# Compact strided keys, split projections, grouped value products and tile-wise ends in a two-layer transformer kernel

**Profiler page.** How to read it: one execution, slowest core, us unless ns; L and a number is a source line. 1 busy time by engine, 2 the same in 40 slices (tenths; PEclk the granted TensorE clock), 3 DMA queues, 4 the chain that set the end, 5 groups by cost and what they waited for, 6 DMA issues and landing times.

```text
span 170.8 us, 3077 instructions; the slowest of 8 cores (165.9 to 170.8 us)
## 1 busy us (share of the span) xinstructions
PE 153.9 (90%) x1086; PEld 129.0 (76%) x1086; DVE 102.9 (60%) x348; ACT 83.7 (49%) x171; POOL 43.4 (25%) x54
## 2 busy tenths in 40 slices
PE   2829999399999999979996989999999999999982
PEld 1528998287899999979874977878777787877741
DVE  0486249995465477887653887666575748475020
ACT  2116457143423834325915395566565754565740
POOL 7132052502359720380412152030210020000000
PEclk9999999879999999999978699999999999999998
DMA  4999910000000000000010005000003000000001
GB/s 121 240 321 274 338 50 6 0 0 0 2 4 0 0 0 4 0 0 2 4 46 0 0 19 132 9 0 0 4 4 77 4 0 0 0 4 0 0 0 65
DMA packets 3107, 7.39 MB, mean 43 GB/s; under 512 B 522, under 2 KB 1044, under 8 KB 2964
## 3 DMA queue, kind: packets, MB, share of 16 engines
q1 hardware_dynamic: 2640, 6.51, 13.2%
q10 hardware_dynamic: 452, 0.68, 1.2%
HBM read 5.75 MB, written 0.26 MB: 35 GB/s over the span
## 4 chain that ended last, share of the span: by engine, by line
PE 77%; DVE 13%; DMA 3%; issue 2%; ACT 2%; POOL 1%; DVEq 0%
PE banks L922 75%; DMA x_tok<-x_dram 3%; DVE junk L867 2%; DVE xn L678 1%; DVE gt L731 1%; PE banks L1113 1%; PE banks L930 1%; ACT experts L419 1%; DVE zs L743 1%; DVE actT L793 1%; DVE gt L722 1%; DVE ln L672 1%; DVE xst L678 1%; POOL ln L555 1%; DVE x_tok L904 0%
## 5 line engine op out<-in xcount | busy, mean ns | idle before, releaser
L867 DVE CUSTOM_DVE_ANT_0 junk<-banks,mask 128x384 f32<-128x384 f32 x64 | 32.7, 554 | 10.3 <-PE banks L922 9.7
L922 PE MATMUL banks<-xh,W1s 128*128 128x384 f32 (+1 forms) x128 | 35.6, 353 | 3.1 <-DVE actT L793 2.9
L487 ACT ACTIVATE sil<-banks,pack 128x384 f32<-128x384 f32 (+1 forms) x32 | 16.6, 526 | 24.3 <-PE banks L922 24.3
L922 PEld LDWEIGHTS banks<-xh,W1s 128*128 128x128 f32 x128 | 25.4, 214 | 3.9 <-issue 3.3
L419 ACT ACTIVATE experts<-banks 128x512 f32<-128x512 f32 x32 | 19.0, 598 | 18.6 <-PE banks L922 18.6
L793 DVE SCALAR_TENSOR_TENSOR actT<-banks,pack,sil 128x384 f32<-128x384 f32 (+1 forms) x32 | 17.2, 548 | 10.2 <-ACT sil L487 10.0
L922 PE MATMUL banks<-xl,W1s 128*128 128x384 f32 (+1 forms) x64 | 21.7, 339 | 0.0
L922 PE MATMUL banks<-experts,actT 128*128 128x128 f32 x160 | 20.4, 275 | 0.0
L922 PEld LDWEIGHTS banks<-experts,actT 128*128 128x128 f32 x160 | 19.6, 192 | 0.7
L922 PE MATMUL banks<-experts,vaug 128*32 128x128 f32 (+1 forms) x256 | 15.4, 335 | 0.3 <-ACT experts L419 0.2
L780 DVE SCALAR_TENSOR_TENSOR x_tok<-banks,w,x_tok 128x128 f32<-128x128 f32 x40 | 11.8, 345 | 5.4 <-PE banks L922 4.8
(11 more groups left out here) (187 smaller groups left out, 249.8 us busy)
## 6 DMA issues: line engine op xcount, KB each, us to landing
experts<-experts_dram SPq DMA_DIRECT2D x8, 384.0 KB, 13.6
pack<-pack_dram SPq DMA_DIRECT2D x1, 1028.0 KB, 16.2
W1s<-ks SPq DMA_DIRECT2D x8, 80.0 KB, 2.1
pack<-pack_dram SPq DMA_DIRECT2D x1, 594.5 KB, 10.1
rcount<-rcount_dram ACTq DMA_DIRECT2D x1, 320.0 KB, 10.5
kz<-ks SPq DMA_DIRECT2D x4, 80.0 KB, 2.1
x_tok<-x_dram ACTq DMA_DIRECT2D x1, 256.0 KB, 5.8
x_tok<-x_dram SPq DMA_DIRECT2D x1, 256.0 KB, 5.6
```

The source lines that it names most:

```text
L487: S.activation(sil[:, u % 2, 0:n], bank[2 * (u % 2)][:, 0:n], ACT.Silu, bias=b1[:, j, e:e + 1]).then_inc(sil_ready, 1)
L867: V.tensor_tensor_reduce(junk[:, 2 * (n % 2) + m, :].rearrange("p (k n) -> p k n", k=3), scores[:, :, m * P:(m + 1) * P], mask1[:, tile, : ...
L922: return pe.matmul(o, l, r_, start=first, stop=last, **k)
```

**Starting point.**

| what | value |
|---|---|
| time, median of 3 runs | 172.59 us (172.58 to 172.86) |
| span of the profiled execution, slowest core | 170.8 us (cores 165.9 to 170.8) |
| PE busy | 153.9 us, 90% |
| DVE busy | 102.9 us, 60% |
| ACT busy | 83.7 us, 49% |
| chain that ended last | PE 77%, DVE 13%, DMA 3% |
| exponential of 128x512 on ACT, mean of one | 598 ns |

**Computes.**

```python
xn = layernorm(x)                                   # x: (4, 1024, 128)
Q, K, z = xn @ WQ.T, xn @ WK.T, cumsum(xn) / counts
fwd = (Q @ V_b) * cumsum(K @ W_b)                   # inv and tri alike
x = x + (fwd @ U_b.T + ...) / counts @ WO.T + sum_over_top2(score * (silu(a) * g) @ W2)   # a, g = xn @ W1 + b1
xn = layernorm(x)
q, k, v = split(xn @ c_attn_w + c_attn_b)           # 16 heads of 8
# per block of 64 queries: keys are every 4th token of all (causal mask) and the 64 of the own block (causal mask)
w = softmax(q @ concat(k[3::4], k_block).T / sqrt(8) + mask)
x = x + (w @ concat(v[3::4], v_block)) @ c_proj_w + c_proj_b + real(ifft(fft(xn) @ w_freq)) + bias
```

**Patch.** The first three token tiles are transferred alone and the rest follow on the same queue. Own strided keys get packed columns behind the others (`KC`), and their mask, now by blocks of 64, is written into spare rows of these columns; the strided keys of the own block are masked there and the matching rows of the local values are doubled. The mask product goes. Projections of the running sums use high and low parts in three passes. The three value steps of a unit stand together, one unit later. The first unit's maxima are taken per head with 32 rows from the packed keys, so that they need no row transfers. Products without use keep TensorE going before the first units. Value and output biases become one shift of the tokens. The routing work and the running sums change their order. In the last unit the two tiles go separately through normalising, projection and output.

```diff
-R_AT = (3, 2)
-WARM = (10, 0)
+R_AT = (4, 2)
+WARM = (8, 9, 2)
+BUSY, BESIDE = 4, (0, 0, 2, 2)
+KC = TOK + NG
 # steps of unit u
-        steps += [("P", u - 1, 2), ("O", u - 1, 0)] * (u > 0)
         steps += [("A", u + 1, 3)] * more
-        steps += [("S", u, 1), ("S", u, 2)]
-        steps += [("T", u - 1, 0)] * (u > 0)
-        steps += [("P", u, 0), ("S", u, 3)]
+        steps += [("S", u, 1)]
+        if u:
+            steps += [("P", u - 1, i) for i in range(len(PARTS))] + [("O", u - 1, 0)]
+        steps += [("S", u, 2)]
         steps += [("N", u + 1, 0), ("M", u + 1, 0)] * more
+        steps += [("S", u, 3)]
+        steps += [("W", u - 1, 0)] * (u > 0)
...
 # transfers
-            sp.dma_start(x[:, 0:NO, :], a["x"][:, 0:NO, :]).then_inc(x_in, 16)
-            sp.dma_start(experts[:, 0, :], a["experts"][0]).then_inc(expert_in[0], 16)
-            sp.dma_start(pack0[:, :], a["pack0"]).then_inc(pack0_in, 16)
+            sp.dma_start(x[:, LN1[0], :], a["x"][:, LN1[0], :]).then_inc(x_in, 16)
+            sp.dma_start(early[:, :], a["early"]).then_inc(early_in, 16)
+            sp.dma_start(experts[:, 0, 0:2 * HF], a["experts"][0][:, 0:2 * HF]).then_inc(first_in, 16)
+            sp.dma_start(x[:, LN1[1], :], a["x"][:, LN1[1], :]).then_inc(xo_in, 16)
...
 # maxima (A), scores (S)
+                    if n < len(BESIDE):
+                        busy(BESIDE[n], AB[n % 2][0])
+                    if g == 0:
+                        for k, keys in enumerate((slice(TOK, KC), slice(OWN, TOK), tiles[tile])):
+                            for m in range(2):
+                                r = 2 * (i % 2) + m
+                                rows = slice(32 * r, 32 * r + 32)
+                                last = mm(bank[AB[n % 2][m]][:, k * P:(k + 1) * P], qs[rows, heads, tiles[tile]],
+                                          ks[rows, 0, keys], k == 0, k == 2, skip_group_check=True)
+                        last.then_inc(a_ps, 1)
+                        return
-                    mm(first[:, 0, :, :], q, k[:, two, ST - 1:OWN:ST], True, False, skip_group_check=True)
+                    mm(first[:, 0, :, :], q, k[:, two, TOK:KC], True, False, skip_group_check=True)
...
-                        if part == "own":
-                            last = mm(o.rearrange("p (m k) -> p m k", m=2), identr[:, :],
-                                      mstr_r[:, pair(p)].unsqueeze(1).broadcast_to([P, 2, PW]), False, True,
-                                      skip_group_check=True)
...
 # variance
-                V.tensor_tensor(s0, even, odd, ALU.add)
...
+                for k in range(t.start, t.stop):
+                    last = V.bn_aggr(moments[:, k, :], stats[:, k, :])
...
 # projections
-                        mm(bank[6][:, 0:n], LQ[:, 0:2 * R], xc).then_inc(r_ps, 1)
-                        mm(bank[7][:, 0:n], LK[:, 0:2 * R], zc).then_inc(r_ps, 1)
+            def project(o, at, high, low):
+                mm(o, Lh[:, at:at + 2 * R], high, True, False)
+                mm(o, Ll[:, at:at + 2 * R], high, False, False)
+                mm(o, Lh[:, at:at + 2 * R], low, False, True).then_inc(r_ps, 1)
...
 # value and output biases
-                    mm(o[:, 0:m * D].rearrange("p (j d) -> p j d", d=D), ones[0:1, 0:P],
-                       w1["bv"][0:1, :].unsqueeze(1).broadcast_to([1, m, D]), True, False, skip_group_check=True)
-                        mm(o[:, tiles[t - lo]], ones[0:2, 0:P], bias2[:, 0:D], t == lo, False, skip_group_check=True)
+                        mm(bank[7][:, 0:D], ones[0:2, 0:P], bias2[:, 0:D], True, False)
+                        mm(bank[7][:, 0:D], bvT[:, :], w1["cproj"], False, True).then_inc(shift_ps, 1)
...
 # before the units
+            def busy(n, b):
+                for _ in range(n):
+                    mm(bank[b], identr[:, :], wreph[:, 0, :, :].rearrange("p h e -> p (h e)"))
...
+            wk.run(layer1, GAP_STEPS[5:] + STEPS[0:2])
             pe.wait_ge(identr_ready, 3)
-            wk.run(layer1, STEPS)
+            busy(BUSY, 1)
+            wk.run(layer1, STEPS[2:])
```

More of the change, by code:

```diff
@@ L82 @@
 MID = CHUNKS[0][1] * P
-PIECES = [[("Q", 0, MID), ("K", 0, MID), ("K", MID, TOK), ("Q", MID, OWN)],
-          [("Q", 0, MID), ("K", 0, MID), ("K", MID, TOK), ("Q", MID, OWN)]] + \
-         [[("K", 0, OWN), ("K", OWN, TOK), ("Q", 0, OWN)]] * (HG - 2)
+PIECES = [[("Q", 0, MID), ("K", 0, MID), ("K", MID, TOK), ("Q", MID, OWN)] for _ in range(HG)]
 KZ = 3
@@ L95 @@
 END_SB = (1, 3, 4, 5)
+UB1, FB1 = (4, 5), (1, 3)
 OB = 7
@@ L151 @@
 FILLS = fill_banks()
+FILL_OF = {step: n for n, step in enumerate(s for s in ALL_STEPS if s[0] in MISC)}
 FILLS_OF = {b: sum(f[0] == b for f in FILLS) for b in (4, 5, 6, 7)}
@@ L156 @@
 class Walk:
-    def __init__(self):
-        self.before = dict.fromkeys("VKANMSPOTYUF", 0)
     def run(self, do, steps):
         for step in steps:
+            self.step = step
             do(self, *step)
-            self.before[step[0]] += 1
     def fills(self):
-        return sum(self.before[k] for k in MISC)
+        return FILL_OF[self.step]
     def misc(self):
@@ L176, in piece @@
     def piece(self):
-        return self.before["K"]
+        return PIECE[self.step[1:]]
 def build(nc, a, out):
@@ L200, in build @@
         ident = e_["ident"]
+        B1 = pack0_at["b1"].start
         b1 = w["b1"].rearrange("p (k e) -> p k e", e=E)
         stats, ln = sb("stats", [P, NX, 6]), sb("ln", [P, 7, NX])
+        moments = sb("moments", [P, NX, 2])
         power, warm = sb("power", [P, NX]), sb("warm", [P, 1])
@@ L305, in sub, with strided, every @@
             return slice((t - CHUNKS[c][0]) * P, (t - CHUNKS[c][0] + 1) * P)
+        def strided(lo, hi):
+            return slice(TOK + lo // ST, TOK + min(hi, OWN) // ST)
+        def every(lo, hi):
+            return slice(ST - 1, min(hi, OWN) - lo, ST)
         def converted(piece):
             if piece == DVE_PIECE:
-                return k0_ready, GH
+                return k0_ready, 1
             return qk_ready, piece + (piece < DVE_PIECE)
@@ L318, in pair, with other_half @@
             return slice(p * PW, (p + 1) * PW)
+        def other_half(p):
+            return pair(1 - p)
         def misc_full(eng, wk):
@@ L359, in _ @@
             S = nc.scalar
[L360 to L364, removed]
             def xn2_out(c):
@@ L522, in _ @@
                         S.activation(bl[:, 0, :], bqs[:, :], ACT.Identity, scale=e_["low"][:, 0:1]).then_inc(identr_ready, 1)
-                    if c == 0 and e == 6:
-                        act.wait_ge(g_ps, 1)
-                        S.activation(aT[:, :, :], bank[7][:, 0:2 * D].rearrange("p (k n) -> p k n", k=2), ACT.Copy,
-                                     scale=1.0 / D).then_inc(g_sb, 1)
-                    if c == 1 and e == 0:
-                        act.wait_ge(g_ps, 2)
-                        S.activation(G[:, :], bank[7][:, 2 * D:3 * D], ACT.Copy).then_inc(g_sb, 1)
+                    if c == 1 and e == 1:
+                        act.wait_ge(rank_ps, 1)
+                        act.wait_ge(kz_clear, 1)
+                        for r in range(GH):
+                            S.activation(kz0[:, r, TOK:KC], bank[6][:, 0:P], ACT.Copy)
+                        S.activation(bvT[:, :], bank[6][:, P:2 * P], ACT.Copy).then_inc(rows_ready, 1)
                     if c == 1 and e == LN2_AT:
@@ L533, in _ @@
                         xn2T_out(0)
+                        act.wait_ge(shift_ps, 1)
+                        S.activation(shift[:, :], bank[7][:, 0:D], ACT.Copy).then_inc(shift_sb, 1)
                     if c == 1 and e == QK_AT:
@@ L562, in _ @@
             root(LN1[0], 1)
+            pool.wait_ge(xn_ready, 1)
             low(0)
             root(LN1[1], 2)
+            low(2)
             pool.wait_ge(xn_ready, 2)
@@ L570, in _, with z_low @@
             G_.tensor_tensor(gsum[:, 2, :], gsum[:, 0, :], gsum[:, 1, :], ALU.add).then_inc(gsum_ready, 1)
-            low(2)
             low(3)
-            pool.wait_ge(rcount_in, 16)
-            pool.wait_ge(scan_ready, 1)
-            G_.tensor_tensor(z[:, 0:OWN], zs[:, 0:OWN], rcount[:, 0:OWN], ALU.mult).then_inc(z_ready, 1)
-            for e in range(4, E):
-                low(e)
+            low(4)
+            pool.wait_ge(set2_sb, 1)
+            G_.tensor_tensor(Ll[:, 0:6 * R], L[:, :], Lh[:, 0:6 * R].bitcast(F32), ALU.subtract)
+            G_.tensor_tensor(Ll[:, 6 * R:7 * R], w["xt"], Lh[:, 6 * R:7 * R].bitcast(F32), ALU.subtract).then_inc(Ll_ready, 1)
+            def z_low(c):
+                pool.wait_ge(zh_ready, c + 1)
+                G_.tensor_tensor(zl[:, cols[c]], z[:, cols[c]], zh[:, cols[c]].bitcast(F32), ALU.subtract).then_inc(zl_ready, 1)
+            z_low(0)
+            low(5)
+            low(6)
+            z_low(1)
+            low(7)
             def masks_transposed():
-                G_.memset(mstr[:, :], 0.0)
+                G_.memset(rank[:, :], 0.0)
```

(116 more changed lines are left out.)

346 lines of the change are left out of this document (215 added, 131 removed).

**Estimate beforehand.** The prediction took TensorE to bound the kernel, busy 153.9 of 170.8 us. Terms 8.5 + 3.5 + 1.9 + 2 - 1 were given as 15 us, less a discount for waits: 156.5 us, range 151 to 162.5.

**Effect.** The kernel now needs 14.9% less time.

The kernel after takes 146.81 us (median of 4 runs, 146.73 to 147.0), the kernel before 172.73 us beside it; the ratio is 0.8508, 95% interval 0.8493 to 0.8524. That is 25.9 us less; the prediction said 16. Some executions on record ran in a slower state, with a lower clock on the cores of one die or over 1.5% above the fastest of their kernel; medians, ranges and differences here are without them.

The account below looks back on a forecast made before the run.

Parts of the forecast that it names:

- The units: Attention units: mask product gone and packed keys in the maxima steps, counted together as 8.5 us less.
- The mask product: Attention units: the product over strided columns held TensorE 0.24 us, 16 times; removing it gives 3.8 us.
- The strided read: Maxima steps: three products take 0.55 us, packed about 0.36; in 28 steps up to 5 us.
- Grouping the value steps: Attention units: grouping the value products should give a little more, left out of the sum.
- routing gap: Between 24 and 32 us: 1.9 us of idle TensorE, which the new order should fill.
- the first tokens' earlier arrival: Start: three tiles sent alone, a shorter variance chain and no other statistics in between; 3.5 us earlier.
- Ahead of the units: From 85 to 93 us: dropping row transfers and adding busy products returns 2 us of 3 (idle time and low clock).
- the bias products: Bias products that go and the shift that replaces them were expected to about cancel.
- The additions: High and low projections and busy products, expected to add 1 us.
- The way to slower: Units: later value products hold back probability buffers, exposing exponentials (8 us), and clock 0.79 (13 us): about 177 us; slower 0.05.
- a discount for waits that open behind: Whole kernel: taken off the summed 15 us gain before the 156.5 us forecast; no size given.

**Why the time fell by more than predicted.**

**The main cause, shown.** The largest part of the 25.9 us is TensorE's own stream in the attention units, which fell from 65.5 to 54.5 us. With three parts of it undone together (packed own keys in the maxima steps, whose scores VectorE reduces to row maxima; no mask product; the value steps, probabilities times values, in one stretch) the kernel after takes 154.64 us instead of 146.81: 7.8 of the 11.0 us. A unit's period is 6.95 us with them and 8.07 without.

**The units, predicted 8.5 us, measured 11.0.** The mechanism was right, the sizes in it were not. The mask product was read as 0.24 us, and where two of them are put back in each unit they hold 0.22 and 0.32. The strided read was put at 5 us; put back alone it costs 2.3 us (149.11 us). The prediction took 0.19 us off each of 28 maxima steps, from a step that stood beside a value step and held 0.55 us; a step away from one held 0.47, the stride itself holds 0.12, and VectorE's maxima now pace part of the unit. Grouping the value steps was left out of the sum; it takes 0.27 us off each unit (1.71 to 1.44 us). The last unit by tiles was not counted at all; the steps at the end are 3.1 us shorter.

**The step that failed: the first chunk, priced as a routing gap.** The prediction gave the first tokens' earlier arrival 3.5 us and the idle time between 24 and 32 us 1.9 us, 5.4 together. The stretch up to the second chunk (the last two token tiles) fell by 11.8 us: 4.5 before the first expert product and 7.3 in the first chunk (three token tiles through all eight experts). The start itself was priced well: on the slowest core TensorE turns the first tokens 3.55 us earlier (8.04 instead of 11.59), and the first expert product came 3.6 us earlier on the mean of the eight cores. The other 0.9 us on the slowest core lie between that turning and the first expert product, 2.04 us before and 1.10 after: the first products now read only the tokens' high parts and no longer wait for VectorE's low parts (`xl`). What failed is the first chunk, priced as 1.9 us of waiting. Two things were read wrongly there. First, the prediction put nothing on products that ran at TensorE's lower clock. On the slowest core, the timeline of the kernel before has the products of 384 columns 0.32 us apart, and 0.17 later:

```profile
11.59 0.87 PE L930 MATMUL banks<-early,xst 128*128 128x128 f32 x3 [3.72 <-DVE xst L678]
...
13.63 0.69 PE L922 MATMUL banks<-xh,W1s 128*128 128x384 f32 x1 [0.21 <-DVE xl L695]
...
17.00 0.52 PE L922 MATMUL banks<-xl,W1s 128*128 128x384 f32 x1
17.32 0.52 PE L922 MATMUL banks<-xh,W1s 128*128 128x384 f32 x1
...
28.24 0.33 PE L922 MATMUL banks<-xl,W1s 128*128 128x384 f32 x1
28.41 0.34 PE L922 MATMUL banks<-xh,W1s 128*128 128x384 f32 x1
...
32.99 0.66 PE L922 MATMUL banks<-xh,W1s 128*128 128x384 f32 x1 [2.91 <-DVE actT L793]
```

The first expert's twelve products took 4.0 us (13.63 to 17.64) and the second's 3.8 (19.09 to 22.86), the third's 2.2 (26.39 to 28.59), the fourth's 3.7 (32.99 to 36.65): about 5 us lost on this core. TensorE had stood idle for 3.7 us before the first tokens were turned, and for 2.9 us before 32.99. The stretches of the kernel before show why the column of the clock did not tell (length, PE busy, granted clock, DMA share, GB/s):

```profile
13.60:19.00 5.40, 5.37 (x19) 1.00 0.96 283
...
33.00:36.30 3.30, 3.30 (x11) 0.51 0.00 0
```

From 13.6 to 19.0 it reads 1.00 at the same 0.32 us that it calls 0.51, the 1.2 GHz level, from 33.0 on. The weights that streamed in at the start did not slow these products: with a longer warm-up alone seven of eight cores ran them 0.17 us apart. So the distance between starts, and not the column, tells the clock here. The Trainium skill, TensorE: Matmul & The Clock Gate, section "Seeing it yourself", warns that the clock events of a trace have been observed to be unreliable on trn2 and should be cross-checked. The trace agrees: the column reads 1.00 where the starts are 0.32 us apart. The Trainium skill gives on the same page, section "Wait — 56ns, not 53.3ns?", the start-to-start time as columns / 1.2 GHz at the lower clock and columns / 2.4 GHz plus about 2.5 ns at the higher, for 384 columns an estimate of 0.32 and 0.16 us. The rows agree with 0.32 and 0.17.

Second, the wait for the routing was counted as the idle time up to 32 us, 1.9, while it lasted 2.9 and ended at 32.99.

By the two traces, the first chunk's 7.3 us are about 5 us of products at the lower clock, 1.3 us less waiting (2.9 us before, 1.6 after) and 1.2 us of filter products that moved behind the second chunk, less 0.6 us of products that moved in from ahead of the first expert. How much each cause gives alone is another matter: a longer warm-up alone made the kernel before 1.6 us faster (170.63 us), the search for the second-best expert moved later alone 1.9 us (170.68 us). In the kernel after, the warm-up left out costs only 0.7 us (147.53 us) and the first chunk gets no longer (36.9 to 37.3 us on the eight cores against 36.5 to 37.8); the chain that ended last runs there over VectorE, from the second transfer of tokens to the running means. So warm-up is not the cause of the 11.8 us by itself; earlier tokens (the first 192 KB alone land after 3.4 us where 256 KB took 5.6 beside another transfer), the clock and the routing's order work together. How the 11.8 us divide among these causes stays open; the early tokens and the new order of the first products were not tried alone.

**Ahead of the units, predicted 2 us, measured 2.1 from the second chunk to the first scores.** The clock matters here as said: without the eight products of no use that keep TensorE going ahead of the units, the kernel takes 150.03 us, 3.2 more, at a clock of 0.50 from 82 to 92 us. That the size agrees is partly luck, as two terms were not in it. The 1.2 us of filter products moved into this stretch. And the bias products, which the prediction let cancel against the shift, did not: before, they held TensorE for 2.9 us (0.42, 0.42, 0.41, 0.84 and 0.81 us by starts, some at the lower clock), and the shift's products hold 0.7 (63.62 to 64.36). The first unit's maxima without row transfers were not tried alone.

**The additions, predicted to cost 1 us.** The split projections cost TensorE nothing: a projection of 256 columns in full precision took 0.43 us (64.81 to 65.24) in the second chunk before, its three passes 0.36 (53.32 to 53.68) after. But making the low part of the running means is a new step, 1.0 us on GpSimd at 29.57, and it stands in the chain that ended last. The second chunk as a whole fell by 0.8 us, as a wait of 0.9 us for VectorE (at 75.8 us before) is gone.

**The way to slower.** Exponentials exposed by the later value steps did not show: TensorE's waits after have none for them inside the units, and the clock reads 1.00 in every unit. What opened instead is the wait for VectorE's maxima, 2.3 us over five units.

**The sum.** The prediction's terms, 8.5 + 3.5 + 1.9 + 2 - 1, add up to 14.9 us, which gives 157.7 us, and a discount for waits that open behind could only make that longer. The 156.5 us forecast lie 1.2 us below, so they do not follow from the sum.

**What to carry to other kernels.**

Before pricing a stretch of TensorE, measure the distance between starts of equal products in it: here 0.32 us instead of 0.17 was the lower clock while the clock's column read 1.00, and it cost more than the idle time beside it. Price a step from several of its places, since what stands beside it can be in its time (0.55 us next to a value step, 0.47 away from one), and price one part of it by a run where only that part is put back. When an engine's stream is cut, look at which engine stands right behind it (here VectorE's maxima, 0.28 to 0.65 us in each of five units): the next cut is worth less.

**What the runs showed of the hardware that was not expected.**

- The granted clock read 1.00 from 13.6 to 19.0 us while products of 384 columns came 0.32 us apart, the distance that goes with 0.51 elsewhere.
- The cores of one execution differ most in the stretches where the lower clock stands: in the kernel before, the first chunk took 41.3 to 44.7 us and the gap ahead of the units 17.5 to 19.3, with units of 65.5 us on all eight; after, 36.5 to 37.8, 16.5 to 16.6 and 54.5. The slowest core makes the time: its span fell by 25.7 us (170.8 to 145.1), the mean of the eight by 24.1 (168.6 to 144.5).
- Without products of no use ahead of the units, a wait of TensorE of 0.9 us with shorter ones beside it was followed by a clock of 0.50 for 10 us (82 to 92), in which TensorE was busy for 9.94 us.
- Reading one fp32 column in four as the moving operand halves the rate: 0.12 us more for 256 columns.
